# Graph attention, linear attention and experts on one core: half of the score products on GpSimd, an attention pair's last tile in another order, the first experts' weights loaded in the stage before

## The chip, the cores and the metric

The kernel runs on one core of a Trainium2 chip. A core has engines with their own instruction queues: PE (TensorE, matmuls and transposes; PEld is its weight load), DVE (VectorE), ACT (ScalarE), POOL (GpSimd) and SP (SyncE, which here only starts DMAs). They meet through semaphores. The metric is the device time of one execution in microseconds, the median over runs.

## The reference

One layer over 3125 nodes of 256 values and 50,000 directed edges. The rows of x are normalised to xn, and three things are made of them:

```python
xn = _layernorm(x, axis=-1)
x = x + gnn(xn) + mix(xn)          # both read xn
x = x + ffn(_layernorm(x))         # eight experts, one for each token
# gnn: attention over edges, four heads of 64
logx = logmap0(xh).reshape(H, n, DH)
s_i = jnp.einsum('hnd,hd->nh', logx, att[:, :DH])
s_j = jnp.einsum('hnd,hd->nh', logx, att[:, DH:])
alpha = leaky_relu(s_i[dst] + s_j[src], 0.2)   # softmax over each dst, then sum of a * logx[src]
# mix: eight heads of linear attention
kv = jnp.einsum('bshm,bshk->bhmk', phi_k, v)
attn = jnp.einsum('bshm,bhmk->bshk', phi_q, kv) / z[..., None]
# ffn: at most C rows for each expert
hmid = relu(buf @ w1 + b1); ybuf = hmid @ w2 + b2
```

phi is exp(u - sq) of a projected query or key, so a pass over all keys (which sums kv) has to end before the pass over the queries of the same head begins.

## The kernel before, in words

The nodes are 25 tiles of 125 rows. The program is a row of blocks; between two of them all engines meet.

1. *Nodes and scores* (to 172.6 us of the span). Row statistics and the node matmuls; then the scores: for each of four heads h, DVE multiplies the head's rows NT (125 x 1600, kept in GACC) by the two halves of the attention vector (lines 655 to 661, s_ = 0 and 1, into `prod`, two buffers that lie in ACC) and sums both products into SIJ with one reduce. NT comes back from DRAM head by head (`nt_in`). SP then writes the table ft_dram (the rows that the edges gather, line 310), and, once all four reduces are through, sj_dram (the scores of the source side, line 314); the block's end waits for both (`tab_out`).
2. *Mixer block A* (172.7 to 741.8): `mixer_block(True)`. The eight heads are four pairs g. Block A runs pairs 0 and 1, block B pairs 2 and 3; each pair has a key pass (ph 0) and a query pass (ph 1) of 25 tiles, so 50 tiles for a pair. Beside the attention, GpSimd gathers the rows of sj_dram for the edges here, with 416 indirect DMAs (line 852).
3. *Edge softmax* (741.9 to 792.7).
4. *Mixer block B* (792.8 to 1552): `mixer_block(False)`. Beside the attention of pairs 2 and 3, each tile carries a unit u of the edges' weighted sum: GpSimd fetches ft_dram rows into G0 or G1, DVE builds the one-hot matrix OH and the weighted rows RS (lines 1313 to 1317), PE multiplies them (line 977), and `sums` (line 1276) adds the four results, which come through two PSUM banks, into GACC. In tile u the sums are those of unit u - 1, and PE's third and fourth result wait for the first two sums.
5. *Last stage* (1552 to 1751.7, block at line 1571): residual, normalisation, routing; SP writes `out` rows (line 1627), GpSimd scatters each token's row into its expert's buffer (line 1642).
6. *Experts* (1752 to 1988, block at line 2019): for each of eight experts, W1 and W2 (1 MB each) and the token rows BE (512 KB) come in by SP's `load` (lines 2065 to 2067), are split into a high and a low part, and PE does the matmuls. One semaphore, `w_full`, counts the three loads of an expert, and everything that reads any of them waits for all three.

Around the change: `without_last(g)` (lines 1186 to 1192) takes the last column block out of the weights of pair g, for k and then for q, four DVE instructions. It is called by the first pair's `setup`, and for the second pair at the head of the first pair's last query tile, before that tile's own work. `setup(g + 1)` (line 1194 on) then copies the transposed weights that PE has made of them (line 1201) and forms the low parts WL (line 1206) and ML (line 1209). `wide_flat` is the place of x's transposed rows (25 x 256 values in each partition); in the last stage it holds x itself.

No planner sets this order: each engine runs its instructions as they are written, and where one waits, all behind it on its engine wait too.

Of the kernel before, what the change touches and what calls it, by code (L numbers as in the profile page):

```python
# [92 lines left out]
def one_pass(ap):  # L93


    return ap.bitcast(F32R)
# [12 lines left out]
def build(nc, x, src, dst, gW, gb, gatt, gbc, Wq, bq, Wk, bk, Wv, bv, Wo, bo, proj, W1, bias1, W2, bias2,  # L109
          g1, beta1, g2, beta2, gate_w, gate_b, w1, b1, w2, b2, out):  # L110
    top = ExitStack()
    with top:
# [22 lines left out]
        out_kept = sem("out_kept")  # L135

        layers = top.enter_context(ExitStack())
# [5 lines left out]
        wide_flat = sb("wide_flat", [P, T * D])  # L143
# [26 lines left out]
        hb2 = sem("hb2"); lx_out = [sem(f"lx_out{k}") for k in range(5)]; nt_in = [sem(f"nt_in{h}") for h in range(GH)]  # L170
# [28 lines left out]
        with ExitStack() as ctx:  # L199
# [120 lines left out]
            def _(pool):  # L320
# [31 lines left out]
                pool.wait_ge(er_rows, 16 * SB)  # L352

# [122 lines left out]
            def _(v):  # L476
# [177 lines left out]
                for h in range(GH):  # L654
# [50 lines left out]
        def mixer_block(first):  # L705

            ctx = ExitStack()
            with ctx:
# [460 lines left out]
                def _(v):  # L1169
# [16 lines left out]
                    def without_last(g):  # L1186

                        for k, loaded in (("k", wk_in), ("q", wq_in)):
                            v.wait_ge(loaded, 48 * (g + 1))
                            v.tensor_tensor(WS[k][:, 0, :], WS[k][:, 0, :], LAST[k][:], ALU.subtract)  # L1190
                            v.scalar_tensor_tensor(out=WS[k][:, 1, :], in0=LAST[k][:], scalar=less[:], in1=WS[k][:, 1, :],
                                                   op0=ALU.mult, op1=ALU.add).then_inc(set_v, 1)

                    def setup(g):
                        if g == g0:
                            without_last(g)
# [80 lines left out]

                    def make(ph, g):
                        def tile(t, par, B, Q, u):
                            if ph == 1 and g == g0 and last_(t):  # L1280
                                without_last(g + 1)
# [22 lines left out]
                            else:  # L1304
# [4 lines left out]
                                if not (isinstance(u, int) and u < 2):  # L1309
                                    v.wait_ge(o_full, 4 * (u - 1))  # L1310
                                v.wait_ge(g_in[par], (64 * (u - par) // 2 if isinstance(u, int) else 32 * (u - par)) + 64)
                                rel4 = relT[:, bass.ds(4 * u, 4)].unsqueeze(2).to_broadcast([P, 4, R])
                                v.tensor_tensor(OH[:, par], iota_f[:, 0:R].unsqueeze(1).to_broadcast([P, 4, R]), rel4, ALU.is_equal)
                                at4 = AT[:, bass.ds(4 * u, 4), :]
                                v.tensor_copy(RS[:, par, :, D:], at4)
                                for k in range(4):
                                    last = v.tensor_tensor(RS[:, par, k, 0:D].rearrange("p (h d) -> p h d", h=GH),  # L1317
                                                           G[par][:, k, :].rearrange("p (h d) -> p h d", h=GH),
                                                           AT[:, bass.ds(4 * u + k, 1), 0:GH].rearrange("p a h -> p (a h)").unsqueeze(2).to_broadcast([P, GH, DH]), ALU.mult)
# [989 lines left out]
```

## Time and profile before

| | us |
|---|---|
| median of 3 runs | 1990.15 |
| the runs | 1990.38, 1990.15, 1987.81 |
| the profiled execution's own time | 1989.65 |
| its span (first to last instruction) | 1988.0 |
| PE busy in the span | 1657.3 (83%) |
| DVE busy | 1350.2 (68%) |
| POOL busy | 975.3 (49%) |
| ACT busy | 760.5 (38%) |

Times in the rows below are microseconds from the start of the span, and a duration that is named ns is in nanoseconds. "x4" is a count of instructions that were merged into one row; "[3.28 <-DVE GACC L1276]" says that the engine had been idle for 3.28 us and which event ended that. Of a DMA, the row shows when SP issued it, not when the data arrived. The profiled execution's own time is 1.65 us over its span.

### The profile page before, as it was taken

What the parts mean: (1) busy time and instruction counts of PE and PEld (TensorE: products, weight loads), DVE (VectorE), ACT (ScalarE), POOL (GpSimd) and SP (SyncE); (2) the same over time, 40 slices, a digit from 0 to 9 for tenths busy, and PEclk for the clock granted to TensorE, in tenths of its full rate; (3) what the DMA queues carried; (4) which work ended last, traced back from release to release, by engine and by line L of the source; (5) the groups of instructions that cost most, each with busy time, mean ns of one, the idle gap of its engine ahead of it and who ended that gap; (6) DMA issues with size and microseconds to landing.
All of it is one profiled execution on the core that took longest, in us unless ns stands there. A gap on an engine that the chain in (4) does not pass through costs nothing. (4 is left out here: it accounts for less than half of the span.)

```text
span 1988.0 us, 35234 instructions
## 1 busy us (share of the span) xinstructions
PE 1657.3 (83%) x8893; PEld 1357.3 (68%) x8894; DVE 1350.2 (68%) x3780; ACT 760.5 (38%) x1899; POOL 975.3 (49%) x1060
## 2 busy tenths in 40 slices
PE   1904996998998986999999999998999784549996
PEld 0603785877886765888777778886777563438885
DVE  3675784775776768566676766666677898646775
ACT  1431442443443445333233323332333344435552
POOL 0203777777777750577565536775655000421222
PEclk9956996999998997999999999999999796569998
DMA  5073112111111111222322254226222441473420
GB/s 136 4 131 90 28 32 59 27 29 26 33 33 22 28 26 36 80 82 84 109 79 74 71 168 139 82 83 149 73 71 71 94 101 39 116 196 121 147 89 24
DMA packets 150897, 153.25 MB, mean 77 GB/s; under 512 B 72421, under 2 KB 124066, under 8 KB 150838
## 3 DMA queue, kind: packets, MB, share of 16 engines
q1 hardware_dynamic: 107396, 84.00, 16.0%
q0 software_dynamic: 41760, 67.94, 13.7%
q10 hardware_dynamic: 1684, 0.65, 0.2%
q8 instruction: 24, 0.39, 0.1%
q14 instruction: 33, 0.27, 0.0%
HBM read 123.35 MB, written 32.44 MB: 78 GB/s over the span
## 5 line engine op out<-in xcount | busy, mean ns | idle before, releaser
L852 POOL DMA_INDIRECT GACC<-sj_dram,idxT x416 | 424.0, 1019 | 135.2 <-issue 135.2
L1276 DVE TENSOR_TENSOR GACC<-bank,GACC 125x265 f32 x416 | 179.6, 432 | 213.1 <-PE bank L977 135.7
L863 POOL DMA_INDIRECT G1B<-ft_dram,sidxB x208 | 221.7, 1066 | 88.4 <-issue 47.2
L863 POOL DMA_INDIRECT G0B<-ft_dram,sidxB x208 | 214.4, 1031 | 94.0 <-issue 53.1
L977 PE MATMUL bank<-RSB,PD 128*125 128x265 f32 x832 | 231.9, 397 | 16.1 <-DVE GACC L1276 16.0
L977 PEld LDWEIGHTS bank<-RSB,PD 128*125 128x125 f32 x832 | 148.7, 187 | 72.4 <-DVE GACC L1276 45.1
L1154 ACT ACTIVATE WqTA<-bank,nsqA 125x256 f32<-125x256 f32 x200 | 83.9, 471 | 226.5 <-DVE nsqA L1295 158.3
L1141 ACT ACTIVATE WqTB<-bank 125x256 f32<-125x256 f32 x200 | 74.8, 379 | 230.8 <-PE bank L985 230.8
L2085 POOL DMA_INDIRECT out_dram<-O,ids x32 | 34.4, 1074 | 187.7 <-DVEq L2245 180.4
L1154 ACT ACTIVATE WqTB<-bank,nsqB 125x256 f32<-125x256 f32 x200 | 83.9, 470 | 94.6 <-PE bank L985 94.6
L1642 POOL DMA_INDIRECT buf_dram<-ROW,scidx x25 | 30.2, 1208 | 163.7 <-issue 149.6
L1061 PE MATMUL bank<-KVOB,WvTB 128*125 128x257 f32 x400 | 98.1, 388 | 0.0
L1050 PE MATMUL bank<-XN,WqTB 125*128 (+1 forms) x400 | 94.9, 380 | 0.0
L1061 PEld LDWEIGHTS bank<-KVOB,WvTB 128*125 128x125 f32 x400 | 77.1, 193 | 13.7
L1050 PEld LDWEIGHTS bank<-XN,WqTB 125*128 125x128 f32 x400 | 75.7, 189 | 11.9
L985 PE MATMUL bank<-MHB,xtmB 128*125 128x512 f32 x200 | 81.9, 490 | 0.0
L1291 DVE SCALAR_TENSOR_TENSOR bank<-bank,XN 125x255 f32<-125x255 f32 x200 | 80.5, 444 | 1.4 <-PE bank L994 0.6
L1130 ACT ACTIVATE WvTB<-bank 128x500 f32<-128x500 f32 x50 | 29.4, 588 | 127.8 <-PE bank L1011 127.8
L985 PE MATMUL bank<-WHB,xtmB 128*125 128x512 f32 x200 | 76.3, 462 | 0.0
L2140 PE MATMUL bank<-W2l,Hh 128*128 128x256 f32 (+1 forms) x256 | 75.1, 294 | 0.0
L2255 DVE TENSOR_TENSOR Hl<-H,Hh 128x490 fp32r<-128x490 f32 x64 | 42.3, 669 | 47.1 <-ACT Hh L2181 45.8
L1317 DVE TENSOR_TENSOR RSB<-G0B,AT 128x256 f32<-128x256 f32 x208 | 74.0, 418 | 0.0
(551 smaller groups left out, 4724.4 us busy)
## 6 DMA issues: line engine op xcount, KB each, us to landing
RBA<-rel_dram SPq DMA_DIRECT2D x104, 125.0 KB
buf_dram<-ZB SPq DMA_DIRECT2D x32, 257.0 KB, 7.6
W1e<-in_L_ffn_w_dram SPq DMA_DIRECT2D x8, 1024.0 KB, 7.0
W2e<-in_L_ffn_w_dram SPq DMA_DIRECT2D x8, 1024.0 KB, 10.9
GACC<-sj_dram,idxT POOLq DMA_INDIRECT x416
BR<-buf_dram POOLq DMA_DIRECT2D x8, 516.0 KB, 7.0
BE<-buf_dram SPq DMA_DIRECT2D x8, 512.0 KB, 4.3
G0B<-ft_dram,sidxB POOLq DMA_INDIRECT x208, 2.8
```

The lines of the kernel that those rows point to most:

```text
L852: pool.indirect_dma_start(out=SJ[:, u, :], out_offset=None, in_=sj_dram, in_offset=bass.IndirectOffsetOnAxis(ap=idxT[:, u:u + 1], axis=0)) ...
L863: pool.indirect_dma_start(out=G[par][:, k, :], out_offset=None, in_=ft_dram, in_offset=bass.IndirectOffsetOnAxis(ap=sidx[:, par, k:k + 1], ...
L977: pe.matmul(bank[6 + k % 2][0:R, 0:265], OH[:, par, k, :], RS[:, par, k, :], start=True, stop=True).then_inc(o_full, 1)
L985: last = pe.matmul(to[0:R, :], one_pass(x_[:, par, k, :]), one_pass(w_[:, k, :]), start=(n + k == 0), stop=(n + k == 3))
L1050: last = pe.matmul(to, EB[:, 1 - par, cols], row(XN, t - 1), stop=last_(t), **kw)
L1061: last = pe.matmul(bank[3 + h][0:R, 0:D + 2 if first else D + 1], p_[:, 2 * h + mb, :], k_[:, 2 * h + mb, :], start=(n == 0), stop=(n == 2 ...
L1141: last = act.activation(EB[:, par, h * D:(h + 1) * D], bank[0][0:R, h * D:(h + 1) * D], ACT.Square, scale=SCALE * 0.5 ** 0.5, accum_out=sq ...
L1154: last = act.activation(EB[:, par, h * D:(h + 1) * D], bank[1][0:R, h * D:(h + 1) * D], ACT.Exp, bias=nsq[:, par, h:h + 1])
L1276: v.tensor_tensor(acc, bank[6 + k % 2][0:R, 0:265], acc, ALU.add).then_inc(o_used, 1)
L1291: last = v.scalar_tensor_tensor(out=form, in0=form, scalar=1.0, in1=row(XN, t)[:, 0:D - 1], op0=ALU.mult, op1=ALU.mult, accum_out=sq[:, pa ...
L1317: last = v.tensor_tensor(RS[:, par, k, 0:D].rearrange("p (h d) -> p h d", h=GH), G[par][:, k, :].rearrange("p (h d) -> p h d", h=GH), AT[: ...
L2140: last = pe.matmul(bank[6 + j % 2][0:m, 0:D], one_pass(h_[:, f, j * P:j * P + m]), one_pass(w_[:, par, f, :]), start=(n == 0), stop=(n == ...
```

## The change

Three edits.

**Scores.** A helper `weighted(eng, h, s_)` forms one product on the engine that it is given. GpSimd forms the four products of s_ = 0 and raises `tg_full` for each; DVE forms those of s_ = 1 and waits for `tg_full` ahead of each reduce. GpSimd's products stand last in its part of the block; they wait for the rows (`nt_in`) and for the reduce that frees the buffer.

**Last query tile of a block's first pair.** `without_last` takes one of k and q. In that tile (`joint`), k's part now stands behind the sums (in block A behind the forms and scores of the tile) and ahead of the attention's output, and q's part behind it. In block B the tile's edge unit (now a helper, `unit`) isn't built in the tile but in `setup(g + 1)`, behind WL.

**First experts' weights.** `wide_flat` outlives the first blocks. In the last stage, when x's rows in it have been read (`n2_full` at T), SP loads W1 and W2 of expert 0 and W1 of expert 1 into it, ahead of the writes of `out`. The experts' block uses that place as W1's two buffers and W2's first one; its first `load` brings only BE, its second only BE and W2.

```diff
@@ scores @@
+            def weighted(eng, h, s_):
+                return eng.tensor_tensor(prod[:, h % 2, s_], NT[:, :, h, :], attr[:, s_, h, :].unsqueeze(1).to_broadcast([R, T, DH]), ALU.mult)
...
+                for k in range(5):
+                    pool.wait_ge(lx_out[k], 32)
+                for h in range(GH):
+                    pool.wait_ge(nt_in[h], 32)
+                    if h > 1:
+                        pool.wait_ge(sij_ready, h - 1)
+                    weighted(pool, h, 0).then_inc(tg_full, 1)
...
-                    for s_ in range(2):
-                        last = v.tensor_tensor(prod[:, h % 2, s_], NT[:, :, h, :], attr[:, s_, h, :].unsqueeze(1).to_broadcast([R, T, DH]), ALU.mult)
-                    c(last)
+                    c(weighted(v, h, 1))
+                    v.wait_ge(tg_full, h + 1)
                     v.tensor_reduce(SIJ[:].rearrange("r t (s h) -> r h s t", s=2)[:, h], prod[:, h % 2], AX.X, ALU.add).then_inc(sij_ready, 1)
@@ mixer blocks @@
                             v.tensor_tensor(one_pass(WL[:]), WS["k"][:], WH[:], ALU.subtract).then_inc(k_split, 1)
+                            if g > g0:
+                                unit(2 * HB - 1, 1)
...
-                            if ph == 1 and g == g0 and last_(t):
-                                without_last(g + 1)
+                            joint = ph == 1 and g == g0 and last_(t)
...
+                                if not joint:
+                                    unit(u, par)
                                 if sums_due:
                                     sums(u - 1, regs, 2, 4)
...
+                            if joint:
+                                without_last(g + 1, "k")
                             if ph == 1 and not zero(t):
                                 v.wait_ge(att_full, done(Q - 1))
...
+                            if joint:
+                                without_last(g + 1, "q")
@@ last stage @@
+                sp.wait_ge(n2_full, T)
+                load_w1(sp, 0, 0)
+                load_w2(sp, 0, 0, W2e0)
+                load_w1(sp, 1, 1)
                 for g in range(groups):
                     sp.wait_ge(res_full, g + 1)
@@ experts @@
-                    sp.dma_start(W1e[:, par], w1.rearrange("e (k p) f -> e p k f", p=P)[one].rearrange("e p k f -> (e p) k f")).then_inc(w_full[par], 16)
-                    sp.dma_start(W2e[:, par], w2.rearrange("e (c p) d -> e p c d", p=P)[one].rearrange("e p c d -> (e p) c d")).then_inc(w_full[par], 16)
+                    if not (isinstance(e, int) and e < 2):
+                        load_w1(sp, e, par)
+                    if not (isinstance(e, int) and e == 0):
+                        load_w2(sp, e, par, W2e[par])
```

DVE's rows in block B, last query tile of pair 2, before. GACC gets the sums; early holds the next pair's weights, lastk and lastq what is taken out of them; PD and RSB are the unit's OH and RS; ISA is a wait.

```order
L1190 TENSOR_TENSOR early<-early,lastkB 128x512
L1191 SCALAR_TENSOR_TENSOR early<-lastkB,lessB,early 128x512
L1190 TENSOR_TENSOR early<-early,lastqB 128x512
L1191 SCALAR_TENSOR_TENSOR early<-lastqB,lessB,early 128x512
L694 TENSOR_LOAD tI
L694 ISA x8
L1276 ISA
L1276 TENSOR_TENSOR GACC<-bank,GACC 125x265
L1276 ISA
L1276 TENSOR_TENSOR GACC<-bank,GACC 125x265
L1313 TENSOR_TENSOR PD<-iota_f,relT 128x500
L1315 COPY RSB<-AT 128x4x9
```

The same place after, from the same start:

```order
L707 TENSOR_LOAD tI
L707 ISA x8
L1292 ISA
L1292 TENSOR_TENSOR GACC<-bank,GACC 125x265
L1292 ISA
L1292 TENSOR_TENSOR GACC<-bank,GACC 125x265
L1292 ISA
L1292 TENSOR_TENSOR GACC<-bank,GACC 125x265
L1292 ISA
L1292 TENSOR_TENSOR GACC<-bank,GACC 125x265
L1202 TENSOR_TENSOR early<-early,lastkB 128x512
L1203 SCALAR_TENSOR_TENSOR early<-lastkB,lessB,early 128x512
```

The four sums lead, and the two instructions for k follow them; the unit is gone from here, and q's two stand four instructions further on.

DVE's rows a little later, in the setup of pair 3, before (bcp and KVO are bias columns, WkT the transposed weights, WL and ML the low parts):

```order
L1344 SCALAR_TENSOR_TENSOR ACC<-bank,rzB,ACC 125x256
L1197 COPY bcpB<-bcB 128x4
L1198 COPY KVOB<-bcpB 128x512
L1201 COPY WkTB<-bank 128x512 x2
L1206 TENSOR_TENSOR WLB<-early,WHB 128x1024
L1209 SCALAR_TENSOR_TENSOR MLB<-bank,MHB 128x512 x2
L1219 COPY WvTB<-bank 128x512 x2
```

And after:

```order
L1202 TENSOR_TENSOR early<-early,lastqB 128x512
L1203 SCALAR_TENSOR_TENSOR early<-lastqB,lessB,early 128x512
L1210 COPY bcpB<-bcB 128x4
L1211 COPY KVOB<-bcpB 128x512
L1214 COPY WkTB<-bank 128x512 x2
L1219 TENSOR_TENSOR WLB<-early,WHB 128x1024
L1300 TENSOR_TENSOR PD<-iota_f,relT 128x500
L1302 COPY RSB<-AT 128x4x9
L1304 TENSOR_TENSOR RSB<-G1B,AT 128x256 x4
L1225 SCALAR_TENSOR_TENSOR MLB<-bank,MHB 128x512 x2
L1235 COPY WvTB<-bank 128x512 x2
```

q's part now stands ahead of this row, and the unit's three rows between WL and ML.

SP's rows at the experts' start, before (b1e and O are the two bias loads):

```order
L2065 DMA BE<-buf_dram 128x4x256
L2066 DMA W1e<-in_L_ffn_w_dram 128x2x1024
L2067 DMA W2e<-in_L_ffn_w_dram 128x8x256
L2070 DMA b1e<-in_L_ffn_b_dram 128x64x1
L2071 DMA O<-in_L_ffn_b_dram 1x2048
L2065 DMA BE<-buf_dram 128x4x256
L2066 DMA W1e<-in_L_ffn_w_dram 128x2x1024
L2067 DMA W2e<-in_L_ffn_w_dram 128x8x256
```

After:

```order
L2105 DMA BE<-buf_dram 128x4x256
L2112 DMA b1e<-in_L_ffn_b_dram 128x64x1
L2113 DMA O<-in_L_ffn_b_dram 1x2048
L2105 DMA BE<-buf_dram 128x4x256
L1398 DMA W2e<-in_L_ffn_w_dram 128x8x256
```

The first two experts' W1 and the first one's W2 are gone from here; they stand in the last stage, ahead of the ten writes of `out`.

## Rows read from the trace of the kernel before

**Rows 1.** Windows view: us; PE, PEld, DVE, ACT, POOL busy; PEclk; DMA share; GB/s.

```profile
792.80:1552.00 759.20, 728.69 (x3248) 582.49 (x3248) 503.61 (x1399) 263.14 (x868) 459.19 (x521) 0.98 0.33 93
1769.00:1988.00 219.00, 199.89 (x1240) 177.44 (x1240) 150.40 (x249) 108.41 (x157) 39.20 (x38) 0.96 0.32 110
```

**Rows 2.** Timeline of the scoring: start, us, engine, work, [idle before <-releaser].

```profile
137.92 3.56 DVE L659 TENSOR_TENSOR ACC<-GACC,attr 125x1600 f32<-125x1600 f32 x2 [0.79 <-DMA GACC<-lx_dram]
152.63 5.37 SPq L310 DMA_DIRECT2D ft_dram<-GACC  x2
165.99 1.86 SPq L314 DMA_DIRECT2D sj_dram<-SIJ  x2
172.70 0.19 POOL L841 MEMSET zr<- 1x128 f32 x1 [71.97 <-POOLq L199]
```

**Rows 3.** Groups by line, 137 to 167 us: busy us, mean ns, idle.

```profile
L659 DVE TENSOR_TENSOR ACC<-GACC,attr 125x1600 f32<-125x1600 f32 x8 | 14.2, 1817 | 0.8 <-DMA GACC<-lx_dram 0.8
L661 DVE TENSOR_REDUCE SIJ<-ACC 125x50 f32<-125x3200 f32 x4 | 13.9, 3488 | 0.1
```

**Rows 4.** Windows view behind the scoring, columns as in rows 1.

```profile
153.50:162.50 9.00, 0.00 (x0) 0.00 (x0) 8.93 (x6) 0.00 (x0) 0.00 (x0) 0.50 1.00 315
162.50:166.50 4.00, 0.00 (x0) 0.00 (x0) 3.46 (x1) 0.00 (x0) 0.00 (x0) 0.50 0.46 90
166.50:169.00 2.50, 0.00 (x0) 0.00 (x0) 0.00 (x0) 0.00 (x0) 0.00 (x0) 0.50 0.63 20
```

**Rows 5.** Waits of SP's queue, 160 to 175: us, times, longest.

```profile
SPq L199 <- DMA sj_dram<-SIJ: 4.3, 1, 4.3
```

**Rows 6.** The groups by line, by form, of GpSimd over the span.

```profile
L342 POOL COPY XN<-xns 125x256 f32 x22 | 8.8, 400 | 78.5 <-DVE xns L563 78.5
```

**Rows 7.** Block A: one group by line, and the drains at its block's end.

```profile
L852 POOL DMA_INDIRECT GACC<-sj_dram,idxT x416 | 424.0, 1019 | 135.2 <-issue 135.2
...
L708 POOLq DRAIN  x2: 6335/8366/10398, 735.3 to 1532.8; - x2
L708 DVEq DRAIN  x2: 442/483/524, 737.5 to 1551.5; - x2
```

**Rows 8.** The timeline around block B's last query tile of pair 2.

```profile
1155.93 1.90 PE L1061 MATMUL bank<-KVOB,WvTB 128*125 128x257 f32 x8
...
1159.43 0.68 DVE L1190 TENSOR_TENSOR early<-early,lastkB 128x512 f32<-128x512 f32 x1
...
1161.96 0.43 DVE L1276 TENSOR_TENSOR GACC<-bank,GACC 125x265 f32 x1
1162.44 1.68 PE L977 MATMUL bank<-RSB,PD 128*125 128x265 f32 x4 [3.28 <-DVE GACC L1276]
...
1163.92 3.31 PE L1061 MATMUL bank<-KVOB,WvTB 128*125 128x257 f32 x8
...
1169.11 1.29 DVE L1201 COPY WkTB<-bank 128x512 f32<-128x512 f32 x2
...
1175.33 1.29 DVE L1209 SCALAR_TENSOR_TENSOR MLB<-bank,MHB 128x512 fp32r<-128x512 f32 x2 [3.80 <-ACT MHB L1099]
```

**Rows 9.** The timeline of the expert stage's start.

```profile
1765.20 1.91 ACT L2164 ACTIVATE W1h<-W1e 128x2048 fp32r<-128x2048 f32 x1 [33.07 <-DMA W2e<-in_L_ffn_w_dram]
...
1770.98 1.18 PE L2125 MATMUL bank<-BTh,W1h 128*128 128x490 f32 x2 [3.78 <-DVE BTl L2204]
...
1773.17 1.21 DVE L2272 CAST b2s<-O 1x2048 fp32r<-1x2048 f32 x1
```

**Rows 10.** The source view of L2065 around 1752: the first expert's token rows.

```profile
L2065 SPq DMA_DIRECT2D BE<-buf_dram x1: 411/411/411, 1752.0 to 1752.0; - x1
...
DMA to landing us min/median/max: 4.2/4.2/4.2
```

**Rows 11.** The source view of the last stage's block end.

```profile
L1571 SPq DRAIN  x1: 7/7/7, 1720.5 to 1720.5; - x1
L1571 POOLq DRAIN  x1: 2090/2090/2090, 1749.4 to 1749.4; - x1
```

More of the change, by code:

```diff
@@ L169, in build @@
         pre_psum = sem("pre_psum"); pre_used = sem("pre_used"); sc_v = sem("sc_v"); sc_a = sem("sc_a")
-        hb2 = sem("hb2"); lx_out = [sem(f"lx_out{k}") for k in range(5)]; nt_in = [sem(f"nt_in{h}") for h in range(GH)]
+        hb2 = sem("hb2"); tg_full = sem("tg_full"); lx_out = [sem(f"lx_out{k}") for k in range(5)]; nt_in = [sem(f"nt_in{h}") for h in range(GH)]
         sij_ready = sem("sij_ready"); tab_out = sem("tab_out"); cf_psum = sem("cf_psum"); cf_used = sem("cf_used")
@@ L1184, in _, with without_last @@
                     v.wait_ge(c_in, 48 if first else 64)
[L1186 to L1192, printed above, removed]
+                    def without_last(g, k):
+                        v.wait_ge({"k": wk_in, "q": wq_in}[k], 48 * (g + 1))
+                        v.tensor_tensor(WS[k][:, 0, :], WS[k][:, 0, :], LAST[k][:], ALU.subtract)
+                        v.scalar_tensor_tensor(out=WS[k][:, 1, :], in0=LAST[k][:], scalar=less[:], in1=WS[k][:, 1, :],
+                                               op0=ALU.mult, op1=ALU.add).then_inc(set_v, 1)
                     def setup(g):
                         if g == g0:
-                            without_last(g)
+                            without_last(g, "k")
+                            without_last(g, "q")
                         c(v.tensor_copy(bcp[:], bc[:, 4 * g:4 * g + 4]))
@@ L1276, in sums, with unit @@
                             v.tensor_tensor(acc, bank[6 + k % 2][0:R, 0:265], acc, ALU.add).then_inc(o_used, 1)
+                    def unit(u, par):
+                        if not (isinstance(u, int) and u < 2):
+                            v.wait_ge(o_full, 4 * (u - 1))
+                        v.wait_ge(g_in[par], (64 * (u - par) // 2 if isinstance(u, int) else 32 * (u - par)) + 64)
+                        rel4 = relT[:, bass.ds(4 * u, 4)].unsqueeze(2).to_broadcast([P, 4, R])
+                        v.tensor_tensor(OH[:, par], iota_f[:, 0:R].unsqueeze(1).to_broadcast([P, 4, R]), rel4, ALU.is_equal)
+                        at4 = AT[:, bass.ds(4 * u, 4), :]
+                        v.tensor_copy(RS[:, par, :, D:], at4)
+                        for k in range(4):
+                            last = v.tensor_tensor(RS[:, par, k, 0:D].rearrange("p (h d) -> p h d", h=GH),
+                                                   G[par][:, k, :].rearrange("p (h d) -> p h d", h=GH),
+                                                   AT[:, bass.ds(4 * u + k, 1), 0:GH].rearrange("p a h -> p (a h)").unsqueeze(2).to_broadcast([P, GH, DH]), ALU.mult)
+                        last.then_inc(r_full, 1)
                     def make(ph, g):
                         def tile(t, par, B, Q, u):
-                            if ph == 1 and g == g0 and last_(t):
-                                without_last(g + 1)
+                            joint = ph == 1 and g == g0 and last_(t)
                             if first and ph == 1 and not zero(t):
@@ L1307, in tile @@
                                     sums(u - 1, regs, 0, 2)
[L1309 to L1319, printed above, removed]
-                                last.then_inc(r_full, 1)
+                                if not joint:
+                                    unit(u, par)
                                 if sums_due:
@@ L1365, in build, with load_w1, load_w2 @@
         consts = early[:].rearrange("p a k -> p (a k)")
+        FF_ = 2 * DT * FF
+        W1e = [wide_flat[:, k * DT * FF:(k + 1) * DT * FF].rearrange("p (k f) -> p k f", k=DT) for k in range(2)]
+        W2e0 = wide_flat[:, FF_:FF_ + DT * FF].rearrange("p (c d) -> p c d", d=D)
+        def load_w1(sp, e, par):
+            sp.dma_start(W1e[par], w1.rearrange("e (k p) f -> e p k f", p=P)[bass.ds(e, 1)].rearrange("e p k f -> (e p) k f")).then_inc(w_full[par], 16)
+        def load_w2(sp, e, par, to):
+            sp.dma_start(to, w2.rearrange("e (c p) d -> e p c d", p=P)[bass.ds(e, 1)].rearrange("e p c d -> (e p) c d")).then_inc(w_full[par], 16)
         G2R, BE2R, GBR = (consts[0:R, k * D:(k + 1) * D] for k in range(3))
@@ L2211, in lows @@
                     for q in quarters:
-                        part = lambda w_: w_[:, par].rearrange("p a b -> p (a b)")[:, q * DT * FF // 4:(q + 1) * DT * FF // 4]
-                        last = v.tensor_tensor(one_pass(part(to)), part(from_), part(high), ALU.subtract)
+                        part = lambda w_: w_.rearrange("p a b -> p (a b)")[:, q * DT * FF // 4:(q + 1) * DT * FF // 4]
+                        last = v.tensor_tensor(one_pass(part(to[:, par])), part(from_[par]), part(high[:, par]), ALU.subtract)
                     if quarters[-1] == 3:
```

12 lines of the change are left out of this document (7 added, 5 removed).

## The prediction

> **What bounds the kernel now.** I read the span's stretches first, since the three edits lie in four places with different limits: from 792.8 to 1552 PE is busy for 728.69 of 759.20 us, from 1769 to the end for 199.89 of 219.00 [rows 1]. In these two stretches time comes back only where PE is made to wait, or ahead of them, by letting them start sooner. The timelines at the four places then show what is waited for.
>
> *Scores.* DVE works from 137.92 to 165.99 without a gap while GpSimd has idled for 71.97 us when block A opens [rows 2]: eight products at 1.82 us and four reduces at 3.49 [rows 3]. But the next thing isn't DVE's: SP issues sj_dram at 165.99 for 1.86 us, then waits 4.3 for its landing [rows 2, 5], so at 172.15. In the windows behind it the reader is to see another load on that path: ft_dram, issued at 152.63, keeps the DMA share at 1.00 until 162.5, and a tail of it runs to 166.5 at 0.46 [rows 2, 4].
>
> *Block A.* GpSimd issues 416 gathers, 424.0 us busy and 135.2 idle, all of this its own issue; its drain starts at 735.3 and takes 6.3 (the smaller of the two), to 741.6 (the other, of 10.4, ends block B's part). DVE's drain starts only at 737.5 but takes half a microsecond [rows 7]. GpSimd ends this block.
>
> *Block B.* At 1159.43 DVE begins the four instructions on the next pair's weights; the first sum comes at 1161.96, and PE, whose next matmul needs it, has idled for 3.28 us. The eight attention matmuls that then run from 1163.92 take 3.31 us; the same eight took 1.90 one tile before [rows 8].
>
> *Experts.* SP issues BE at 1752.0 and it lands 4.2 us later, at 1756.2 [rows 10], but ACT starts at 1765.20, after 33 us of idling that the landing of W2 ends. PE's first matmul of W1 is at 1770.98 [rows 9].
>
> **The change part by part, against the profiled execution's 1989.65 us** (span 1988.0 and 1.65 around it; 0.50 below the median of the runs, 1990.15).
>
> *Scores.* DVE loses four products, 4 x 1.82 = 7.3 us, and its reduce gains a wait for GpSimd, with the next product and reduce behind it on DVE and sj_dram behind those on SP. What GpSimd's product of 125 x 1600 with two inputs takes, no row shows. The nearest is its copy of 125 x 256 in 0.400 us [rows 6], so 2.5 for 1600 values; each input counted as a copy makes 5.0; DVE's own 1.82 is the low end. I take 2.5. All heads but the first are hidden beside DVE's rounds of 1.82 + 3.49 = 5.31, so DVE ends at 137.92 + Tp + 3.49 + 3 x 5.31 = 157.3 + Tp: 159.8, or 159.1 to 162.3, against 165.99, 3.7 to 6.9 sooner.
>
> Little of it is carried. sj_dram's bytes follow ft_dram's on the same queue, and ft_dram's end at 166.5 stays. sj_dram's own traffic, 166.5 to 169.0 at share 0.63 [rows 4], is 1.6 us of all engines' time; 3.15 us lie from there to 172.15. Spread into the idle half of ft_dram's tail it would end at 166.5, 2.5 us sooner; behind the engine that ends last it would end at 168.1, 0.9 sooner; if the tail is drawn out, nothing is won. I take 1.2, near the second, as the queue's order speaks for it. If GpSimd's product needs the place that DVE's product reads from, the two may take turns, and then nothing overlaps but the reduce: from a product of 3.5 us on, where it is as long as the reduce, DVE ends at 137.92 + 4 x (Tp + 1.82) + 3.49: 162.7 at 3.5, 168.7 at 5.0, 2.7 late. Bounds: +2.5 to -2.7.
>
> On this the pages can be weighed. Both engines' first products are released by the same landing [rows 2], so they start side by side. The Trainium skill (SBUF — State Buffer, section Who interferes with whom) says that a VectorE instruction with two SBUF inputs and a GpSimd instruction that reads SBUF contend and the later one waits for the whole of the other, while a reduce never does; no row of before has such a pair to show it. The Trainium skill (GPSIMD Engine Reference, section 3.1) gives 4.5 us for a two-input operation of 2048 values, an estimate of 3.5 for 1600. By both together DVE would end at 162.7, and the sum would stay as it is; taking turns costs only where the product is above 4.3.
>
> *Last tile in block A.* The four instructions are only moved behind others, and PE's and DVE's wait of some 2.7 us (4 x 0.68, the size in block B) can go. GpSimd's issues and drain end the block at 741.6, 3.6 us after DVE's (737.5 and half a microsecond) [rows 7], and don't hang on any of it: 0. If that cover were gone, 2.7.
>
> *Last tile in block B.* The sums start at 1159.43 instead of 1161.96, 2.53 sooner, and PE's attention matmuls at 1161.39 instead of 1163.92. Without the long idling ahead of them I take the tile before's 1.90 instead of 3.31: end at 1163.29. k's two instructions (2 x 0.68) fit beside PE. From the end of these matmuls to the copy of the transposed weights DVE took 1169.11 - 1167.23 = 1.88; now q's two stand there too, 1.36. The copy comes at 1163.29 + 1.88 + 1.36 = 1166.5, 2.6 sooner, and PE's projection of the weights behind it likewise. With 3.31 for the matmuls it is 1.2. The unit, taken out of a place where DVE waited for PE anyway, goes behind WL, where DVE has 3.80 us of idling ahead of ML [rows 8]: the unit is no longer than 3.5, as it stood between 1161.96 and 1167.23 together with four sums like the one of 0.43; if that cover were gone, all of the gain would be lost again. GpSimd, which waits for the unit ahead of its next fetch, gets it later; that fetch is for a unit two tiles on. I take 2.6; the bounds are 1.2 and, where the edge matmuls also run shorter than 1.68, 3.1, and with the unit uncovered -0.9.
>
> *Experts.* All that reads the first expert's loads now waits for BE alone, if the weights have landed: 1765.2 - 1756.2 = 9.0 us sooner, PE's first matmul at 1762.0, and PE from there on is the bound to the end [rows 1], so the shift is carried. The weights' cover: SP loads them in the last stage right behind the reading of x's rows, ahead of its writes of `out`; these ended before 1720.5 and GpSimd's drain at 1751.5 ended the stage [rows 11]. 3 MB at the 315 GB/s of [rows 4] are 10 us, so the writes may end at 1731, with 20 to spare. If that cover were gone, the 10 us would come back. What is late next: the bias loads, which DVE needs at 1773.17 [rows 9]. They queued behind weights that landed at 1765.2, 8.0 us earlier; now they queue behind BE, landed at 1756.2, and are needed at 1764.2: 8.0 again. If they are late, some 2.5 of it is lost. The second expert's load shrinks by 1 MB. I take 9.0, bounds 6.5 to 9.2.
>
> Sum: 1.2 + 0 + 2.6 + 9.0 = 12.8; 1989.65 - 12.8 = 1976.85, and 0.5 on it for the median: **1977.3 us**.
>
> **The rivals.**
> 1. *Biases bind the experts' start.* For it: b1e goes as 4-byte pieces and now comes first. Against: the same 8.0 us. The gain there is 6.5: 1979.8.
> 2. *GpSimd's products bind the scores*, by turns at 4.3 to 7.2 us each. For it: two inputs are twice the copy's, 5.0. Against: one input's size, 2.5. At 5.0 the scores lose 2.7 instead of winning 1.2: 1981.2.
> 3. *More is carried*: block A's 2.7 counts, or sj_dram overtakes (2.5). For it: A's slack is 3.6 us only; against: GpSimd never waits in A. Both: 1973.3.
> 4. *Slower.* The mechanism is again GpSimd's product, at the head of each round, with DVE's product held behind it. Each round takes Tp + 1.82; the other edits' 11.6 us are eaten when DVE ends at 165.99 + 11.6 = 177.6, from Tp = 7.2 on, and the kernel is slower by 4 us from 8.2. At 9.0 DVE ends at 184.7, 18.7 late: 1990.15 - 11.6 + 18.7 = 1997.2. For it: no row of such a product; against: 9.0 is 3.6 times what the copy says.
> That the change doesn't do what it says could be only where the early weights aren't read from their new place; the first load has them no more.
>
> **How the numbers follow.** A measurement of this kernel tells some 0.2%, 4 us, from no change. The forecast's own bounds (scores 0 to 2.5, block B 1.2 to 3.1, experts 7.5, with biases that are late by 1.5, to 9.2) give 8.7 to 14.8 us, 1975.4 to 1981.4; chance 0.66. Biases 0.12, products 0.12, more 0.07, slower 0.03. The range for 8 in 10 reaches to most of rivals 1 to 3: 1973.5 to 1982.5. All but the far end of rival 2 (0.03) and rival 4 is faster by over 4 us: faster 0.93, same 0.04, slower 0.03.
>
> **What would show it.** Scores: a GpSimd group of four with 125 x 1600, its mean near 2.5; DVE's last reduce ends near 160, block A opens near 171.5, and SP's wait for sj_dram is longer than 4.3. Block A lasts 569 as before, GpSimd's drain last. Block B: the edge matmuls of pair 2's last tile without the 3.28 us of idling, 2.6 us less in all. Experts: ACT starts 4.2 us after BE's issue, the DMA named is BE. Wrong it is if GpSimd's product is above 4.3, if ACT idles for the biases, or if the last stage grows.

## The result

The changed kernel takes 1979.82 us (median of 5 runs, 1976.49 to 1980.87) against 1990.01 (5 runs, 1987.81 to 1990.38): a ratio of 0.9946, 95% interval 0.9931 to 0.9960, 10.2 us less. The forecast was 1977.3, 12.8 less; in us the interval runs from 8.0 to 13.7 less, so it holds the forecast. The profiled execution took 1980.41 us, 9.24 less than the 1989.65 of before.

PE runs the same 8893 matmuls in the same order in all kernels of this study, so the n-th of them can be set beside the n-th of before. The table gives the difference of their starts in us (minus: sooner) at places named by their time in the kernel before; `r_after` is the changed kernel in another execution, p_ kernels carry one edit alone, f_ and c_ kernels are told below.

| place (us before) | after | r_after | p_scores | p_mixer | p_weights | f_zeros | c_best |
|---|---|---|---|---|---|---|---|
| 125, ahead of the scores | -0.89 | -0.72 | -0.57 | -0.42 | -0.17 | 0.21 | -0.22 |
| 175, block A opens | -3.61 | -4.29 | -3.96 | -0.08 | -0.02 | -3.00 | -2.97 |
| 720, late in block A | -11.71 | -8.61 | -9.53 | -7.58 | -5.38 | -3.56 | -1.34 |
| 745, edge softmax | -0.43 | -2.34 | -3.23 | -0.08 | 0.01 | -3.16 | -3.70 |
| 800, block B opens | -0.96 | -1.54 | -1.90 | -0.53 | -0.40 | -3.08 | -3.64 |
| 1150, ahead of the last tile | -1.17 | -1.04 | -3.39 | -0.44 | -0.10 | -2.78 | -3.58 |
| 1195, behind the setup | -2.82 | -2.69 | -3.61 | -2.09 | -0.21 | -4.46 | -5.24 |
| 1210 | -0.65 | -0.35 | -0.91 | 0.42 | 0.11 | -6.02 | -6.80 |
| 1570, last stage | -1.36 | -1.30 | -1.35 | -0.98 | -0.67 | -6.48 | -6.90 |
| 1771, experts' first matmul by W1 | -10.04 | -9.99 | -1.41 | -0.99 | -9.37 | -15.24 | -16.76 |
| 1970, PE's last matmuls | -9.26 | -9.12 | -1.34 | -0.92 | -8.51 | -14.35 | -17.00 |

Read down the second column: 0.9 us are there ahead of any edit; 2.7 come around the scores, and 3.2 are gone when block A closes; 0.7 come by 1150, where no edit acts; 1.65 come in the first pair's last tile of block B and 2.2 are gone 25 us later; 0.7 come by 1570, again without an edit; 8.7 come at the experts' start and 0.8 of it goes. That is the 9.26 of the last row: some 2.3 of it stand at places that the change doesn't touch. The edit of p_weights is at work only from the last stage on: its entries above that show what two executions differ by without any edit, up to 0.7 us, and 5.4 at 720, where PE isn't the bound. In the changed kernel it is more: at 745, f_zeros has run the same code as `after` and `r_after`, and the three are 3.16, 0.43 and 2.34 ahead.

**Scores after.** The timeline, as in [rows 2]:

```profile
136.57 1.83 DVE L261 TENSOR_TENSOR ACC<-GACC,attr 125x1600 f32<-125x1600 f32 x1 [0.33 <-DMA GACC<-lx_dram]
136.61 8.23 POOL L261 TENSOR_TENSOR ACC<-GACC,attr 125x1600 f32<-125x1600 f32 x2 [36.74 <-DMA GACC<-lx_dram]
141.66 3.49 DVE L674 TENSOR_REDUCE SIJ<-ACC 125x50 f32<-125x3200 f32 x1 [3.27 <-POOL ACC L261]
...
146.19 3.87 POOL L261 TENSOR_TENSOR ACC<-GACC,attr 125x1600 f32<-125x1600 f32 x1 [1.35 <-DMA GACC<-lx_dram]
...
150.32 1.81 DVE L261 TENSOR_TENSOR ACC<-GACC,attr 125x1600 f32<-125x1600 f32 x1
150.69 4.62 POOL L261 TENSOR_TENSOR ACC<-GACC,attr 125x1600 f32<-125x1600 f32 x1 [0.63 <-DMA GACC<-lx_dram]
...
160.94 4.46 SPq L320 DMA_DIRECT2D sj_dram<-SIJ  x2
169.07 0.19 POOL L854 MEMSET zr<- 1x128 f32 x1 [13.76 <-POOLq L201]
```

Both engines start within 0.04 us; DVE's product is through at 138.4, but its reduce waits until 141.66 for GpSimd's. The first product of GpSimd thus took 5.05 us, the second 8.23 - 5.05 = 3.18, the others 3.87 and 4.62: a mean of 4.19. sj_dram is issued at 160.94 in place of 165.99, and block A opens 8.1 us behind that in place of 6.7. From DVE's first product to the opening it is 32.5 us in place of 34.8.

**Block A after.** The group of the gathers and the drains, as in [rows 7]:

```profile
L865 POOL DMA_INDIRECT GACC<-sj_dram,idxT x416 | 423.5, 1018 | 138.9 <-issue 138.9
...
L721 POOLq DRAIN  x2: 6342/8368/10393, 734.8 to 1531.5; - x2
L721 DVEq DRAIN  x2: 443/482/522, 725.8 to 1550.1; - x2
```

GpSimd ends the block still: DVE is through 11.7 us sooner than before, but GpSimd's drain starts only half a microsecond sooner. Its gathers began 3.6 us sooner, and it stood idle between its issues for 3.7 us more (138.9 in place of [rows 7]'s 135.2).

**Block B after**, at the place of [rows 8]:

```profile
1159.55 0.43 DVE L1292 TENSOR_TENSOR GACC<-bank,GACC 125x265 f32 x1 [1.21 <-issue]
...
1160.04 1.36 PE L990 MATMUL bank<-RSB,PD 128*125 128x265 f32 x4 [2.05 <-DVE GACC L1292]
...
1161.24 1.90 PE L1074 MATMUL bank<-KVOB,WvTB 128*125 128x257 f32 x8
...
1166.29 1.29 DVE L1214 COPY WkTB<-bank 128x512 f32<-128x512 f32 x2
...
1172.50 1.29 DVE L1225 SCALAR_TENSOR_TENSOR MLB<-bank,MHB 128x512 fp32r<-128x512 f32 x2 [1.78 <-ACT MHB L1112]
```

PE still waits 2.05 us for the first sum, where 3.28 stood before. The eight attention matmuls take 1.90 again. The copy comes 2.82 us sooner than the 1169.11 of before, of which 1.17 were there a tile earlier. DVE has 1.78 left of its 3.80 of idling ahead of ML: the unit fits.

**Experts after**, as in [rows 9, 10]; the last row is the landing of BE:

```profile
1755.16 1.91 ACT L2206 ACTIVATE W1h<-wide_flat 128x2048 fp32r<-128x2048 f32 x1 [24.40 <-DMA BE<-buf_dram]
...
1760.94 1.18 PE L2167 MATMUL bank<-BTh,W1h 128*128 128x490 f32 x2 [3.79 <-DVE BTl L2246]
...
1763.12 1.21 DVE L2314 CAST b2s<-O 1x2048 fp32r<-1x2048 f32 x1
...
DMA to landing us min/median/max: 4.5/4.5/4.5
```

BE is now the releaser, as foreseen, and lands 4.5 us behind its issue (4.2 before). SP's issue of it at 1750.65 stands 1.4 sooner than before, PE's first matmul 10.0. In the windows of before and after, in this order (columns as in [rows 1]), one sees how PE began:

```profile
1771.00:1774.30 3.30, 3.30 (x8) 2.76 (x9) 3.30 (x5) 0.30 (x1) 0.00 (x0) 0.50 1.01 384
1774.30:1777.00 2.70, 2.70 (x13) 2.29 (x13) 2.63 (x3) 1.68 (x4) 0.00 (x0) 0.99 1.10 352
```

```profile
1761.00:1766.10 5.10, 5.10 (x13) 4.18 (x14) 5.07 (x6) 1.28 (x2) 0.00 (x0) 0.50 0.81 249
1766.10:1769.00 2.90, 2.90 (x15) 2.46 (x14) 2.80 (x5) 1.84 (x3) 0.00 (x0) 0.99 1.09 368
```

The granted clock is 0.50, the lower of its two levels (1.2 GHz), for 3.3 us behind the first matmul before, and for 5.1 after: 1.8 us more at half speed go with the 0.8 us that the table shows lost between 1771 and the end. The other traces bear that out: from the experts' first matmul by W1 to PE's last one it is 199.9 us where the clock rises 3.4 us behind it (before), 200.7 to 200.8 where it rises 5.1 to 5.3 behind (nine traces with the early weights), 200.1 at 3.9 (f_hold) and 199.7 at 2.9 (c_best). The last two have the early weights as well, so the longer stretch doesn't follow the change in every execution.

### The profile page after: what moved, and what is told of

Its sections match the earlier page's. It is cut to its first block and busy times, and to the rows that moved or that the text cites. A ratio compares the mean times of both kernels' runs of the same rounds, so it can differ in the third digit from the quotient of the medians.

```text
span 1978.8 us, 35242 instructions
## 1 busy us (share of the span) xinstructions
PE 1650.3 (83%) x8893; PEld 1351.3 (68%) x8894; DVE 1344.1 (68%) x3776; ACT 761.0 (38%) x1899; POOL 991.3 (50%) x1064
## 5 line engine op out<-in xcount | busy, mean ns | idle before, releaser
L865 POOL DMA_INDIRECT GACC<-sj_dram,idxT x416 | 423.5, 1018 | 138.9 <-issue 138.9
L872 POOL COPY sidxB<-idxT 128x4 int32 x104 | 27.7, 266 | 101.4 <-DVE RSB L1304 101.1
```

The source lines that it names most:

```text
L865: pool.indirect_dma_start(out=SJ[:, u, :], out_offset=None, in_=sj_dram, in_offset=bass.IndirectOffsetOnAxis(ap=idxT[:, u:u + 1], axis=0)) ...
```

## Experiments

**Each edit alone, and the change again** (`p_scores`, `p_mixer`, `p_weights`: the kernel before with the hunks of that edit; `r_after`: no edit).

> Only GpSimd's products, on the kernel before. Theory (from the two profiles: block A opens 2.7 us sooner once what lies ahead of the phase is taken off, but GpSimd's gathers, which end block A, stall at every 113th gather, and where such a stall meets the next pair's weight loads it grows from some 4 to 7.8 us): GpSimd's products take about 3.2 us alone and up to 5.0 where VectorE's product runs beside them; block A opens some 2.7 us sooner; since the attention here moves together with the gathers, the first stall meets the loads only if the attention also gets ahead by other means, so the time is 1.5 to 3 us less. Rival 1 (the prediction's term): 1.2 us less. Rival 2 (a faster opening is always eaten by block A): 0.

> Only the last query tile's new order, on the kernel before. Theory: in block B, PE is 1.6 to 1.7 us ahead at 1176 (the register loads of the sums, 1.2 us, stand uncovered) and loses up to 2.2 of that again in the next pass's first tiles, where PE waits for an edge unit whose fetch comes late, and runs slowly for 3.4 us after; block A gives nothing, as GpSimd ends it. Time 0 to 1.7 us less. Rival 1 (the prediction's term, 2.6 less, all of it carried): 2.6 less. Rival 2 (the loss at 1200 has nothing to do with this edit): 1.7 less with no loss at 1200.

> Only the early load of the first experts' weights, on the kernel before. Theory: PE's first expert matmul starts 8.7 us sooner after the block's opening, and PE's clock rises some 1 to 2 us later after it than before, so the time is 7.4 to 8.7 us less. Rival (the prediction's term): 9.0 less.

> The changed kernel again, unedited. If the stall of 7.8 us in block A's gathers, and the slow 3.4 us at 1203, belong to the change, they are there again at the same places; if they are chance, one of them is gone and the time is 2 to 4 us lower in that run than the 1980.4 of the profile. Median 1978 to 1980.

Measured against the kernel before on the same chip (1990.16 us, 29 runs), with 95% intervals: scores 0.9985 (0.9973 to 0.9996), mixer 1.0004 (0.9994 to 1.0015), weights 0.9964 (0.9953 to 0.9975), all three 0.9950 (0.9933 to 0.9968). In us: -3.0, +0.8, -7.2, and -10.0 for all; the parts add up to -9.4. The intervals are wide against what was expected: scores 0.8 to 5.4 less, which holds the theory's 1.5 to 3 and rival 1's 1.2 alike; weights 5.0 to 9.4 less, a median a little under the theory's 7.4, with the rival's 9.0 not excluded; mixer from 1.2 less to 3.0 more, which excludes rival 1's 2.6. r_after's median of 1980.72 is a little above the 1978 to 1980 expected, and it has a long stall in block A (5.3 us) and the slow 3.4 us at 1203 again.

In its trace the mixer's edit wins 1.65 us at 1195 (table) and has lost it at 1210. It isn't alone in this: p_scores, with the old order of the tile, loses 2.7 between the same two places, p_weights only 0.3. So the loss there doesn't need the edit, though it eats what the edit won. What makes the edit's median 0.8 us worse than none, when its trace ends 0.9 us ahead of the one of before, no run shows.

**What takes the gain at 1203** (`f_zeros`, on the changed kernel):

```diff
                             for k in range(XE * SLOT // P):
+                                sp.wait_ge(r_full, done(50 + k // 2))
                                 sp.dma_start(buf_dram[k * P:(k + 1) * P, :], Z[:]).then_inc(z_out, 16)
```

> The changed kernel, with SP's 32 writes of zeros into the experts' buffer (257 KB each) spread over 16 tiles of the next pass, two for each edge unit, in place of all in a row behind the value weights. Theory: PE's idling of 1.9 us near 1200 comes from a fetch of edge rows that shares the DMA engines with these zeros, and the slow 3.4 us of PE at 1203 follow on that idling; with the zeros spread both are gone and the time is 2.0 to 2.7 us less than the changed kernel's. Rival (the wait has another cause, the late edge unit): the idling stays at 1.9 and the time is the same within 0.5 us.

The waits of the changed kernel from 1180 to 1215 us (engine, line, what it waited for: us in total, times, longest), then its windows:

```profile
DVE PD L1300 <- DMA G0B<-ft_dram,sidxB: 2.6, 1, 2.6
...
PE bank L998 <- DVE xtlB L1254: 1.9, 1, 1.9
```

```profile
1170.00:1203.00 33.00, 31.04 (x143) 25.36 (x142) 17.70 (x44) 9.28 (x30) 13.28 (x17) 1.00 1.04 299
1203.00:1206.40 3.40, 3.40 (x10) 2.58 (x9) 2.29 (x7) 1.30 (x6) 1.22 (x1) 0.50 0.76 219
```

The wait and the windows of f_zeros, whose work comes 4 us sooner:

```profile
PE bank L999 <- DVE xtlB L1255: 0.8, 1, 0.8
```

```profile
1166.00:1199.00 33.00, 32.89 (x151) 27.36 (x152) 19.96 (x48) 9.57 (x30) 13.47 (x17) 1.00 0.53 143
1199.00:1202.40 3.40, 3.40 (x17) 2.79 (x16) 2.51 (x8) 2.28 (x8) 1.41 (x1) 1.00 0.23 45
```

8 MB of zeros keep the DMA share at 1.04 for 33 us behind the setup; the fetch of edge rows lands late, DVE's unit waits 2.6 us for it, PE behind that 1.9, and then PE has the lower clock for 3.4 us. With the zeros spread, PE's idling is 0.8, the clock stays, and from 1195 to 1210 PE wins 1.56 us in place of losing 2.17. 1.1 of it goes in the tiles in which the zeros are now written, so at 1340 it has gained 2.7 on the changed kernel's profile since 1195. c_best and c_nomix, told below, write the zeros in the same way and win 1.56 and 1.55 from 1195 to 1210; the ten other traces beside that of before lose 0.3 to 2.8 there. The time is 1977.50 against 1989.45 of before, 0.9940 (0.9921 to 0.9958): a gain over the changed kernel isn't separated from none, and the 2.0 to 2.7 less that were expected aren't shown.

The stretch at the lower clock stands in the traces with the longer idling there (the changed kernel and r_after 1.9 and 2.0, p_mixer 2.2, p_scores and f_turn 2.4, f_kfirst 2.5 us) and not in those of before (1.3), p_weights, f_hold, f_actq (1.6) and f_split (1.7). Both orders of the tile are in either group, so it isn't the order that brings it. Nor is it in every execution of one code: f_hold, f_actq and f_split run this place as the changed kernel does and lose only 0.3 to 0.4 us here. Against those three the spread zeros have gained 0.8 at 1340, and not 2.7.

**What takes the gain in block A** (`f_hold`, on the changed kernel):

```diff
                             sp.wait_ge(fin_v, 1 + 3 * (g + 1))
+                            if first:
+                                sp.wait_ge(past, 1)
                             weights(g + 1)
...
+                            if u == 116:
+                                pool.sem_inc(past, 1)
```

> The changed kernel, with the next pair's weight loads in block A (some 1.6 MB) held until GpSimd has issued its 117th gather. Theory: the stall behind the 113th gather is 4.2 us where the loads keep away and 6.2 to 7.8 where they run beside it, and GpSimd ends block A; so the gathers take 556 to 558 us instead of 562, and the time is 1 to 3.5 us less. Rival (the stall's length has nothing to do with the loads): stall and time as in the changed kernel.

GpSimd stalls after its 113th, 226th and 339th gather in all traces. The first of these, in the changed kernel, in p_weights and in f_hold, and SP's issue of the next weights in the changed kernel and in f_hold (timelines):

```profile
322.09 0.46 SPq L193 DMA_DIRECT2D lastkA<-in_L_mix_Wk_dram  x1
...
322.66 0.95 POOL L865 DMA_INDIRECT GACC<-sj_dram,idxT  x1 [0.31 <-issue]
...
330.41 0.94 POOL L865 DMA_INDIRECT GACC<-sj_dram,idxT  x1 [6.81 <-issue]
```

```profile
325.26 0.96 POOL L854 DMA_INDIRECT GACC<-sj_dram,idxT  x1 [0.30 <-issue]
331.49 0.94 POOL L854 DMA_INDIRECT GACC<-sj_dram,idxT  x1 [5.26 <-issue]
```

```profile
321.12 0.96 POOL L867 DMA_INDIRECT GACC<-sj_dram,idxT  x1 [0.30 <-issue]
325.37 0.94 POOL L867 DMA_INDIRECT GACC<-sj_dram,idxT  x1 [3.29 <-issue]
...
326.63 0.41 SPq L192 DMA_DIRECT2D S0A<-in_L_mix_Wk_dram  x1
```

In the kernel before, whose loads were issued at 328.26, 2.1 us into the stall, the idling was 3.25 us; where the loads are issued shortly ahead of the stall it is 5.3 and 6.8, and held away from them 3.3 again. (These are idle times; the expectation's 4.2 and 7.8 count the gather's issue of 1 us as well.) So the theory stands for the stall's length. It doesn't for the block: the gathers were expected to take 556 to 558 us in place of 562, and from the first to the last issue they take 560.6, against 562.0 in the changed kernel's profile and 560.8 in r_after. And p_weights, in which block A is untouched and SP issues the loads from 325.49 on, has the stall of 5.3 too, and its gathers take 558.9 as in the kernel before. So the longer stall isn't the change's doing alone, and it isn't the price of the block: what else makes the gathers take 558.7 (f_zeros) to 562.0 us with the same code, no run shows. Of the 3.2 us that block A took in the changed kernel's profile at most a part is the change's (r_after keeps 1.6 of the 3.6 us it won at the scores, p_scores 2.7 of 3.4, f_zeros all of 3.2). Nor does a run show why GpSimd stalls at every 113th gather at all. The time, 1977.93 against 1989.45, 0.9940 (0.9922 to 0.9958), is not separated from the changed kernel's.

**What holds the opening of block A** (`f_actq`: the loop that writes sj_dram moved from SP's program to the end of ScalarE's):

```diff
-                        sp.dma_start(to, from_).then_inc(tab_out, 16)
+                        act.dma_start(to, from_).then_inc(tab_out, 16)
```

> The changed kernel, with the two writes of sj_dram issued by ScalarE's queue in place of SP's, behind the same four reduces. Theory of the prediction (sj_dram is held by the feature table's writes ahead of it on SP's queue): block A opens up to 2 us sooner than in the changed kernel, some 8 us behind VectorE's last reduce having become 6, and the time is 0 to 2 us less. Rival (the feature table's own landing sets the opening, or the engines that carry both): block A opens as before within 0.5 us.

```profile
161.74 4.35 ACTq L487 DMA_DIRECT2D sj_dram<-SIJ  x2
169.87 0.19 POOL L854 MEMSET zr<- 1x128 f32 x1 [13.76 <-POOLq L201]
```

From the issue to the opening it is 8.13 us on ScalarE's queue, and 160.94 to 169.07, 8.13, on SP's. The order on SP's queue holds nothing. That leaves the rival named there, ft_dram's own landing or the DMA engines that carry both; the trace of f_turn, told next, settles that too. There sj_dram is issued only when the DMA engines have stood idle for 7 us (last columns: DMA share and GB/s), and block A still opens 7.41 us behind it:

```profile
165.00:172.40 7.40, 0.00 (x0) 0.00 (x0) 3.83 (x2) 0.00 (x0) 3.31 (x1) 0.50 0.00 0
```

```profile
172.43 1.86 SPq L320 DMA_DIRECT2D sj_dram<-SIJ  x2
179.84 0.19 POOL L856 MEMSET zr<- 1x128 f32 x1 [10.96 <-POOLq L201]
```

So sj_dram takes some 7 us by itself, and little of the 8.13 is ft_dram's: the prediction's reason for carrying so little was wrong. f_actq's time is 1981.09, 0.9956 (0.9939 to 0.9973).

**Whether the products exclude each other** (`f_turn`, on the changed kernel):

```diff
+                    pool.wait_ge(dv_full, h + 1)
                     weighted(pool, h, 0).then_inc(tg_full, 1)
...
                     c(weighted(v, h, 1))
+                    v.sem_inc(dv_full, 1)
```

> The changed kernel, with each product of GpSimd started only behind VectorE's product of the same head. Theory (the two engines' products exclude each other, and the changed kernel's 5.0, 3.2, 3.9 and 4.6 us are 3.2 and a wait): all four products take 3.2 us, none is longer than 3.3. Rival (GpSimd's product takes 3.2 to 5.0 for another reason, as the traffic of the loads beside it): the four still differ by over 0.5 us.

```profile
L261 POOL TENSOR_TENSOR ACC<-GACC,attr 125x1600 f32<-125x1600 f32 x4 | 13.2, 3308 | 55.1 <-DVEq L674 55.1
```

All four take 3.31 us, as the theory has it. The lengthening in the changed kernel is the rest of DVE's product at GpSimd's start, to 0.1 us: 1.79 of it were left for the first (3.18 + 1.79 = 4.97, measured 5.05), 1.44 for the fourth, which started at 150.69 beside a product that ended at 152.13 (4.62). It goes the other way too. In p_scores GpSimd's first product starts 0.03 us ahead of DVE's, keeps its 3.31 us, and DVE's lasts 4.96, the 3.28 that are left of GpSimd's and its own 1.82, less 0.14:

```profile
136.56 3.31 POOL L259 TENSOR_TENSOR ACC<-GACC,attr 125x1600 f32<-125x1600 f32 x1 [36.37 <-DMA GACC<-lx_dram]
136.59 4.96 DVE L259 TENSOR_TENSOR ACC<-GACC,attr 125x1600 f32<-125x1600 f32 x1
```

In f_turn GpSimd's products no longer run beside the reduces, so block A opens at 179.84, and the single run took 1991.96 us.

**What delays the sums** (`f_kfirst`: in block B's joint tile `without_last(g + 1, "k")` at the tile's head again).

> The changed kernel, with k's two instructions put ahead of the sums again in block B's last query tile of pair 2 (q's stay behind the output). Theory (what delays the sums in the changed kernel is the loading of their four tile numbers into registers, 1.2 us, which k's 1.36 us would cover): PE's edge matmul there starts 0.1 to 0.3 us later against the tile before, not 1.4, and the copy of the transposed weights comes as in the changed kernel within 0.3. Rival (the gap of 1.2 us ahead of the sums is something else): the matmul starts 1.2 to 1.5 us later.

```profile
1157.78 0.68 DVE L1202 TENSOR_TENSOR early<-early,lastkB 128x512 f32<-128x512 f32 x1
1158.37 0.75 DVE L1203 SCALAR_TENSOR_TENSOR early<-lastkB,lessB,early 128x512 f32<-128x512 f32 x1
1159.07 0.43 DVE L1292 TENSOR_TENSOR GACC<-bank,GACC 125x265 f32 x1
...
1159.56 1.36 PE L990 MATMUL bank<-RSB,PD 128*125 128x265 f32 x4 [2.06 <-DVE GACC L1292]
```

From the tile before's attention matmuls (1154.27 here, 1154.76 in the changed kernel) to this matmul it is 5.29 us, and 5.28 in the changed kernel: k's two instructions cost nothing ahead of the sums. The sums need four tile numbers in registers first, the nine rows of one line (`TENSOR_LOAD`, `ISA x8`; these eight aren't waits but work on registers). In the changed kernel DVE's sequencer runs them from 1157.87 to 1159.32, its last instruction before ends at 1158.34, and it idles 1.21 us to the first sum; here they run beside k's two. In the kernel before they were hidden under the four instructions; where the sums lead, they stand bare. The single run took 1980.11 us.

**The first expert's weights counted apart** (`f_split`: the early W1 and W2 of expert 0 raise `we_full`; ScalarE and VectorE make both high and both low parts ahead of the token rows).

> The changed kernel, with the first expert's W1 and W2 counted on a semaphore of their own, so that their high and low parts are made while the token rows are still on their way. Theory: 4.5 us of waiting for the token rows hide 3.8 us of ScalarE's and 5.0 of VectorE's work; PE's first expert matmul comes 1.5 to 2 us sooner, and the time is 1 to 2 us less. Rival (the clock's rise, or the bias loads, set PE's pace there): 0 to 0.5 us less.

```profile
1746.68 1.91 ACT L2209 ACTIVATE W1h<-wide_flat 128x2048 fp32r<-128x2048 f32 x1 [19.78 <-PEq L1605]
...
1755.81 1.18 PE L2167 MATMUL bank<-BTh,W1h 128*128 128x490 f32 x2 [2.58 <-DVE BTl L2249]
...
1759.31 0.67 ACT L2223 ACTIVATE H<-bank,b1e 128x490 f32<-128x490 f32 x1 [4.96 <-DMA O<-in_L_ffn_b_dram]
```

PE's first matmul comes 9.04 us behind BE's issue (1746.77) in place of 10.29, 1.25 sooner, where 1.5 to 2 were expected; then ScalarE waits for the bias rows, which the prediction had named as next. The time, 1979.92, 0.9949 (0.9931 to 0.9967), is not separated from the changed kernel's, so the 1 to 2 us less aren't shown.

**Together** (`c_best`: the edits of f_zeros, f_hold and f_split; `c_nomix`: the same without the last tile's new order).

> The changed kernel with three of the edits tried so far together: the zeros spread over the next pass, block A's weight loads held until the 117th gather, the first expert's weights counted apart. Each removes a wait of its own in its trace, so the sum over the changed kernel is 2.7 (zeros) + 2 to 3.5 (hold) + 1.3 (split): 4 to 7 us less, some 1973 to 1976. Rival (the stages behind take back what the earlier ones win, by PE's slower stretches): 2 us less or nothing.

> The kernel of c_best without the last tile's new order (the order of the kernel before in both mixer blocks). Theory: with the zeros out of the way what the new order wins at 1176, 1.65 us, is carried to the end, so this one is 1.2 to 2 us slower than c_best. Rival (the new order is worth nothing in either surrounding): the same within 0.5 us.

c_best takes 1970.92 us against 1992.36, 0.9897 (0.9882 to 0.9912): 0.5% under the changed kernel's ratio, and outside its interval, so it beats both. That is some 10 us where 4 to 7 were expected. The trace has 7.7 (17.00 against 9.26 at 1970), and 2.4 of these stand at 1150 already, where of the three edits only f_hold's has acted; the rest of the surplus isn't explained. c_nomix takes 1974.09, 0.9911 (0.9898 to 0.9925); the intervals overlap a little, and the longest run of c_best (1972.65) is under the shortest of c_nomix (1972.77). With the zeros out of the way the new order thus goes with some 3 us, where it was worth nothing in p_mixer and 1.2 to 2 were expected. The traces show less of it in that tile: from 1150 to 1195 c_best wins 1.66 and c_nomix nothing, and the 2.7 that c_best leads by at 1150, where only block A's last tile has differed, have no shown cause. In c_best's trace PE is 5.24 us ahead at 1195 and 6.80 at 1210, so here the tile's gain is kept.

## Why the prediction came out as it did

*Scores: 1.2 forecast, 2.3 at the opening in the profile, 3.0 (0.8 to 5.4) in the time of the edit alone.* GpSimd's product was 3.2 us alone and not 2.5, and the two engines take turns, the mechanism of rival 2 at a length at which it doesn't bind: only the first turn shows, and sj_dram was issued 24.4 us behind DVE's start, where 21.9 were forecast and 28.1 stood before: 3.7 us won there in place of 6.2. Yet 2.3 of it reached the opening in place of 1.2, because the step "sj_dram's bytes follow ft_dram's on the same queue" was wrong (f_actq, f_turn): from sj_dram's issue to the opening it is 1.4 us more than in the profile of before, 7.4 to 8.3 in all traces with the new scores and 6.7 to 7.5 in the three with the old. Two signs named for the scores didn't come: GpSimd's mean was 4.19 and not near 2.5 (with 5.05 and 4.62, both partly waiting, above the 4.3 that was to tell against the forecast), and SP's wait for sj_dram was 3.2 us and not longer than 4.3, as the two writes themselves took 4.46 in place of 1.86 to issue. The Trainium skill (SBUF — State Buffer, section Who interferes with whom) has the later of two such instructions wait for the whole of the other; the traces agree, to 0.1 us where GpSimd is the later and to 0.14 where VectorE is. The Trainium skill (GPSIMD Engine Reference, section 3.1) led to an estimate of 3.5 us for GpSimd's product, where 3.2 to 3.3 were measured.

*Block A: 0 forecast.* Right that GpSimd ends it and the reorder doesn't show. But the earlier opening was counted as carried, and there the sum held no price for gathers that take longer: 3.2 us in this profile, 0.7 and 2.0 in p_scores and r_after, nothing in f_zeros. What sets that between executions stays open.

*Block B: 2.6 forecast, 1.65 at 1176, nothing at 1210.* The first error is the term itself: "the sums start at 1159.43" left out the register rows that stand in the order printed ahead of that prediction, 1.2 us. 0.3 of it came back by luck, as the edge matmuls ran 1.36 us in place of 1.68, which only the upper bound had. The full-speed matmuls (1.90) and the unit's cover were right. The second error lies behind the place that was looked at: the fetch that comes late beside the zeros' traffic, and the slow clock on top.

*Experts: 9.0 forecast, 8.7 at the first matmul, 7.9 at the end.* The mechanism was right; the size lost 0.3 to BE's landing and 0.8 behind the first matmul, where the lower clock lasted 1.8 us longer. The biases didn't bind; one step faster (f_split) and they do.

The direction and the range held, and the experts' term, right in its mechanism, carried most of the time. That the middle value is only 2.5 us off, which the interval doesn't tell from none, is partly luck: the scores brought more than their term and block A took it back, block B's term came to nothing, and in the profile some 2.3 us of the lead stand at places that no edit touches. What the sum lacked is that a gain in one stage isn't handed on whole.

## To carry to other kernels

Where an instruction is put ahead of others, count also what the engine's program does between them: loads into registers are free only while something still runs. A gain in a stage is worth what the next bound hands on; line up the same instruction of two traces at several places, and the place where it is lost shows itself. Bulk writes without a hurry (here the zeros) belong beside work that waits for no transfer. And a trace is one execution: before a loss in it is put down to the change, look whether other traces of the same code have it.

## What the chip showed unexpectedly

GpSimd stands idle between its issues for 3.0 to 3.4 us after most of each 113th of 416 gathers (4.2 to 4.5 in three cases), and for 5.1 to 6.9 at the first of them in the nine traces in which 1.5 MB of loads begin 0.7 to 2.0 us ahead of it. Two writes of 16-byte pieces (sj_dram) take 6.7 to 8.3 us from their issue to the opening of the next block, on either of two queues; it was 7.4 where no other DMA had been under way for 7 us. And four values loaded from a table into DVE's registers cost 1.2 us of idling where nothing runs beside them.
